# Layer-norm rows made by ScalarE from scale and offset columns in a mixed MLP, recurrence and expert kernel

### What is the reference?

```python
h = gelu(codebook[x] @ W1 + b1) @ W2 + b2              # 2048 tokens, width 256 -> 1024 -> 256
def _layernorm(x, axis=-1, eps=1e-05):
    m = jnp.mean(x, axis=axis, keepdims=True)
    v = jnp.var(x, axis=axis, keepdims=True)
    return (x - m) / jnp.sqrt(v + eps)
h = h + mingru_two_layers(_layernorm(h))               # two sequences of 1024
h = h + shared_geglu(n) + geglu_of_argmax_expert(n)    # n = _layernorm(h), 8 experts, fp32
```

### Which lines change?

Each normalised row was (x - mean) * rstd in one VectorE instruction; it becomes rstd * x + offset in one ScalarE instruction, with offset = -mean * rstd. GpSimd makes the offset in two more small instructions per block, and ScalarE waits for it. VectorE waits for an earlier offset before it writes over the moments. The places in the order change too: on ScalarE norm 1 stands after the high part of the same step, norm 2 of blocks 0 to 2 after the gates of its step, and that of block 3 at step 40, ahead of `x2_split_hi(2)`; VectorE had it at the start of step 41.

```diff
@@ -262,6 +264,9 @@
 
             g, layer = n // LAYERS, n % LAYERS
             return (2.0 if g else 1.0) / (STATE if layer else 1.0)
+
+
+        norms = ((1, 0), (1, 1), (2, 0), (1, 2), (2, 1), (1, 3), (2, 2), (2, 3))
 
         block = ctx.enter_context(nc.Block())
 
@@ -384,9 +389,15 @@
                     pool.wait_ge(pool_const, 3)
                 else:
                     pool.wait_ge(rstd_done, n)
+                    pool.wait_ge(offset_done, n)
                 pool.tensor_scalar(veps[:], mv[:, h * BT:(h + 1) * BT, 1], EPS, None, ALU.add).then_inc(veps_done, 1)
                 pool.wait_ge(veps_done, n + 1)
                 pool.tensor_tensor(rstd[:, n * BT:(n + 1) * BT], veps[:], mhalf[:], ALU.pow).then_inc(rstd_done, 1)
+                pool.tensor_scalar(less_mean[:], mv[:, h * BT:(h + 1) * BT, 0], -1.0, None, ALU.mult).then_inc(less_done, 1)
+                pool.wait_ge(rstd_done, n + 1)
+                pool.wait_ge(less_done, n + 1)
+                pool.tensor_tensor(offset[:, n * BT:(n + 1) * BT], less_mean[:], rstd[:, n * BT:(n + 1) * BT],
+                                   ALU.mult).then_inc(offset_done, 1)
 
             pool.wait_ge(qT_ps, 4)
             gather(2)
@@ -844,6 +855,17 @@
                 act.wait_ge(x_ps, i + 1)
                 act.activation(xTp[:, 0, :, :].rearrange("p k n -> p (k n)"), ps[:, FLIP, 0:D], ACT.Copy).then_inc(xT_hi, 1)
 
+            def normalise(which, b):
+                n = norms.index((which, b))
+                act.wait_ge(offset_done, n + 1)
+                if (which, b) == (1, BLOCKS - 1):
+                    act.wait_ge(zeroed, 16 * XT)
+                    act.wait_ge(y_zeroed, 16 * (XT - TILES))
+                for i in range(BT):
+                    m = n * BT + i
+                    act.activation(xn2[:, b * BT + i, :], res[:, b * BT + i, :], ACT.Identity, bias=offset[:, m:m + 1],
+                                   scale=rstd[:, m:m + 1]).then_inc(xn_done if which == 1 else xn2_done, 1)
+
             q_hi(0)
             act.wait_ge(small_land, 64)
             for c in range(AHEAD):
@@ -856,6 +878,10 @@
                 else:
                     shared_gelu(c)
                     shared_hi(c)
+                if c % HC == LAG + 1 and HC < c < MLP + HC:
+                    normalise(1, c // HC - 1)
+                if c == 40:
+                    normalise(2, 3)
                 if c in QT:
                     q_hi(QT[c])
                 if c in X1T:
@@ -868,6 +894,8 @@
                     act.wait_ge(dve_const, 1)
                 for u in UNIT.get(c, ()):
                     unit_gates(u)
+                if c in (24, 33, 38):
+                    normalise(2, (24, 33, 38).index(c))
                 if c in W2_PIECE:
                     w2_piece_hi(W2_PIECE[c])
                 if c in GRU_PIECE:
@@ -999,9 +1027,6 @@
                     dve.scalar_tensor_tensor(out=r, in0=ps[:, FLIP + n, :], scalar=1.0 / STATE, in1=r, op0=ALU.mult,
                                              op1=ALU.add).then_inc(state_taken, 1)
 
-
-            norms = ((1, 0), (1, 1), (2, 0), (1, 2), (2, 1), (1, 3), (2, 2), (2, 3))
-
             def row_stats(which, b):
                 n = norms.index((which, b))
                 for i in range(BT):
@@ -1016,21 +1041,12 @@
 
             def row_moments(which, b):
                 n = norms.index((which, b))
+                if n > 1:
+
+                    dve.wait_ge(offset_done, n - 1)
                 for i in range(BT):
                     dve.wait_ge(bn_done, BT * n + i + 1)
                     dve.bn_aggr(mv[:, n % 2 * BT + i, :], stats[:, i, :]).then_inc(mv_done, 1)
-
-            def normalise(which, b):
-                n = norms.index((which, b))
-                dve.wait_ge(rstd_done, n + 1)
-                if (which, b) == (1, BLOCKS - 1):
-                    dve.wait_ge(zeroed, 16 * XT)
-                    dve.wait_ge(y_zeroed, 16 * (XT - TILES))
-                for i in range(BT):
-                    m = n % 2 * BT + i
-                    dve.tensor_scalar(xn2[:, b * BT + i, :], res[:, b * BT + i, :], mv[:, m, 0:1],
-                                      rstd[:, n * BT + i:n * BT + i + 1], ALU.subtract, ALU.mult).then_inc(
-                                          xn_done if which == 1 else xn2_done, 1)
 
             def x1_split_lo(b):
                 for k in range(KD):
@@ -1170,13 +1186,9 @@
                     row_moments(1, b)
                 if after_down and b >= BLOCKS:
                     add_rows(b - BLOCKS)
-                if c % HC == LAG + 1 and HC < c < MLP + HC:
-                    normalise(1, b)
                 if c == 40:
                     state_rows(3)
                     row_stats(2, 3)
-                if c == 41:
-                    normalise(2, 3)
                 if c - 1 in X2T_END:
                     x2_split_lo(X2T_END[c - 1])
                 if c >= MLP:
@@ -1217,8 +1229,6 @@
                 if c in (22, 32, 36):
                     row_stats(2, (22, 32, 36).index(c))
                     row_moments(2, (22, 32, 36).index(c))
-                if c in (24, 33, 38):
-                    normalise(2, (24, 33, 38).index(c))
                 if c in W2_PIECE:
                     w2_piece_lo(W2_PIECE[c])
                 if c in GRU_PIECE:
```

More of the change, by code:

```diff
@@ L168, in build @@
         rstd = small("rstd", [P, 2 * TILES])
+        less_mean = small("less_mean", [P, BT])
+        offset = small("offset", [P, 2 * TILES])
         mhalf = small("mhalf", [P, BT])
@@ L220, in build @@
         acc_ps = sem("acc_ps"); acc_taken = sem("acc_taken"); bn_done = sem("bn_done"); mv_done = sem("mv_done")
-        veps_done = sem("veps_done"); rstd_done = sem("rstd_done"); xn_done = sem("xn_done"); xn2_done = sem("xn2_done")
+        veps_done = sem("veps_done"); rstd_done = sem("rstd_done"); less_done = sem("less_done"); offset_done = sem("offset_done"); xn_done = sem("xn_done"); xn2_done = sem("xn2_done")
         x1_ps = sem("x1_ps"); x1_hi = sem("x1_hi"); x1_lo = sem("x1_lo")
```

### What did one profiled run look like?

One profiled execution on the slowest core, in us unless ns is written; L12 is line 12 of the kernel. 1 busy time (PEld: TensorE's weight loads), 2 busy tenths in 40 slices (PEclk: granted clock), 3 DMA queues, 4 the chain that ended last, 5 costly groups with the idle time before them and its releaser, 6 DMA issues.

```text
span 531.3 us, 9447 instructions
## 1 busy us (share of the span) xinstructions
PE 502.0 (94%) x2928; PEld 437.7 (82%) x2929; DVE 320.8 (60%) x529; ACT 248.2 (47%) x378; POOL 74.7 (14%) x97
## 2 busy tenths in 40 slices
PE   8997998979999799999989899999999999999986
PEld 6896887858887688898878789898898988988855
DVE  2556677676467576848635577743855578373326
ACT  3765683554473256333424645624663555262211
POOL 5330030000000000000740001000100001000740
PEclk9998999998999999999999999999999999999988
DMA  4983012000000000400442167440446175300224
GB/s 129 369 263 143 1 39 80 0 1 1 1 1 2 1 0 1 159 1 1 168 152 81 31 254 267 137 159 30 178 163 212 35 262 184 113 20 20 85 75 158
DMA packets 20586, 52.81 MB, mean 99 GB/s; under 512 B 3280, under 2 KB 14544, under 8 KB 16592
## 3 DMA queue, kind: packets, MB, share of 16 engines
q0 software_dynamic: 5328, 28.32, 15.0%
q1 hardware_dynamic: 15232, 24.15, 13.1%
HBM read 41.71 MB, written 10.75 MB: 99 GB/s over the span
## 4 chain that ended last, share of the span: by engine, by line
PE 79%; DVE 9%; ACT 5%; issue 4%; DMA 1%; POOL 0%; DVEq 0%; POOLq 0%; ACTq 0%
PE ps L241 24%; PE ps L242 24%; PE ps L243 24%; PE ps L679 3%; PE ps L586 1%; DVE v_gate L1047 1%; DVE hs L1064 1%; DVE stats L1015 1%; DVE xn L1031 1%; ACT v_gate L819 1%; ACT t_gate L815 1%; DVE hT L950 1%; PE ps L601 1%; DVE v_gate L1050 1%; ACT a_gate L817 1%
## 5 line engine op out<-in xcount | busy, mean ns | idle before, releaser
L950 DVE TENSOR_TENSOR hT<-ps,hT 128x512 fp32r<-128x512 f32 x64 | 44.1, 689 | 55.9 <-ACT hT L754 34.1
L241 PE MATMUL ps<-w_slots,xTp 128*128 (+1 forms) x160 | 64.2, 401 | 1.4 <-issue 1.4
L243 PE MATMUL ps<-w_slots,xTp 128*128 (+1 forms) x160 | 62.5, 391 | 0.0
L242 PE MATMUL ps<-w_slots,xTp 128*128 (+1 forms) x160 | 62.3, 389 | 0.0
L1260 DVE TENSOR_TENSOR w_slots<-stage,w_slots 128x2048 f32 x24 | 54.9, 2292 | 11.9 <-ACT w_slots L890 11.4
L765 ACT ACTIVATE hT<-ps 128x512 fp32r<-128x512 f32 x32 | 19.2, 598 | 61.1 <-DVE ps L956 58.3
L956 DVE TENSOR_TENSOR ps<-ps,gelub 128x512 f32<-128x512 f32 x32 | 22.2, 695 | 41.8 <-PE ps L243 20.6
L241 PE MATMUL ps<-w_slots,gTp 128*128 (+1 forms) x160 | 46.8, 293 | 0.0
L752 ACT ACTIVATE ps<-ps,b 128x512 f32<-128x512 f32 x32 | 21.1, 661 | 52.4 <-PE ps L243 50.8
L243 PE MATMUL ps<-w_slots,gTp 128*128 (+1 forms) x160 | 45.3, 283 | 0.0
L242 PE MATMUL ps<-w_slots,gTp 128*128 (+1 forms) x160 | 45.2, 283 | 0.0
(11 more groups left out here) (179 smaller groups left out, 1282.9 us busy)
## 6 DMA issues: line engine op xcount, KB each, us to landing
stage<-ew_in POOLq DMA_DIRECT2D x18, 1024.0 KB, 5.2
stage<-ew_in SPq DMA_DIRECT2D x6, 1024.0 KB, 4.8
x_sorted<-zero_row SPq DMA_DIRECT2D x23, 128.0 KB
x_row<-x_sorted SPq DMA_DIRECT2D x21, 128.0 KB, 2.0
y_sorted<-y_row SPq DMA_DIRECT2D x20, 128.0 KB, 1.7
out_rows<-fetched SPq DMA_DIRECT2D x3, 512.0 KB, 3.0
first_stage<-tok_w_in SPq DMA_DIRECT2D x1, 1024.0 KB
first_stage<-tok_w_in SPq DMA_DIRECT2D x2, 512.0 KB
```

What stands on the lines that cost most here:

```text
L241: pe.matmul(dst, lhs_hi, rhs_hi, start=start, stop=False, skip_group_check=shares_bank)
L242: pe.matmul(dst, lhs_hi, rhs_lo, start=False, stop=False, skip_group_check=shares_bank)
L243: return pe.matmul(dst, lhs_lo, rhs_hi, start=False, stop=stop, skip_group_check=shares_bank)
L950: dve.tensor_tensor(hT[:, c % RING, 1, :], ps[:, bank, :], f32(hT[:, c % RING, 0, :]), ALU.subtract).then_inc(h_lo, 1)
```

### How long did it take before?

| | |
|---|---|
| median time, 3 runs | 530.65 us |
| the profiled execution's own time | 532.93 us |
| its span in the trace | 531.3 us |
| TensorE matmul busy | 502.0 us, 94% |
| VectorE busy | 320.8 us, 60% |
| ScalarE busy | 248.2 us, 47% |
| GpSimd busy | 74.7 us, 14% |
| chain that ended last | PE 79%, DVE 9%, ACT 5%, issue 4% |

### Did it help?

Change in run time: +1.6%.

The changed kernel takes 539.81 us (median of 10 runs, 537.06 to 542.15) against 530.46 us for the kernel before, run beside it. The ratio is 1.0159, with a 95% interval of 1.0124 to 1.0194: 8.4 us slower (0.0159 x 530.46); the two medians by themselves lie 9.35 us apart, which is within that interval. The forecast was 531.5 us and "no change that matters". The profiled execution took 540.09 us, its span is 538.1 us.

What follows compares the result with a forecast made beforehand. TensorE, 94% busy, was taken to set the end. The terms, 530.65 - 2.4 - 2.4 - 1.5 + 3.7 + 2.4 + 1.5, gave 531.95 us; with some loss hidden, 531.5 us was predicted, range 527.5 to 535.5.

Steps and rivals of the forecast that it cites:

- the last norm with its slow clock: Step 40: router products start 3.7 us late behind the last norm, and the clock costs about 2.4 us more.
- the norm at step 35: Step 35: transposes of norm 1 wait for gating, high part and four rows on ScalarE, about 1.5 us more.
- the norms at steps 11 and 19: Norm 1 on ScalarE at steps 11 and 19: the forecast's sum has no term for it.
- VectorE's relief: Steps 34 and 39: VectorE, freed of the rows, gives another 1.5 us or so.
- A norm on ScalarE at step 24: Step 24: rows start at 114.2 us behind the gates, saving 2.4 us of idling and 2.4 us of slow clock.
- The last norm delays the router products: Step 40: the norm ahead of block 2's high parts makes the router products start near 227.3, 3.7 us late.
- The slow clock behind that wait: Step 40: an idle time like the one at step 24 should cost the clock about 2.4 us too.
- Some of the loss should be hidden: Whole kernel: some loss overlaps other work, so the sum of 531.95 us becomes a forecast of 531.5 us.
- its strongest rival: Clock falls at step 35 and doesn't fully return at step 24: 536.3 us; slower by over 1% had chance 0.12.

### Why was the prediction wrong?

**The main cause of the slowdown** is the place of the last block's second norm in ScalarE's order. At step 40 it stands ahead of the high parts of block 2, and ScalarE waits there 3.15 us for GpSimd's offset and then works 2 us on the rows. TensorE, which needs the high parts for the router products, waits 4.51 us, and after that runs for more than 8 us at a granted clock of 0.50. From the transposes of block 2's rows to the router products of block 3 the kernel takes 22.15 us where it took 13.52: 8.6 us lost, while everything else between the first norm and those products nets a gain of 2.3 us. The kernel as a whole was measured 8.4 us slower. With this norm put behind the high parts, everything else as changed, the ratio fell from 1.0159 to 1.0025. With this norm alone moved in the kernel before, the kernel took 535.36 us against 527.44 (ratio 1.0125).

The forecast's terms add up to 1.3 us; the same terms in the traces add up to 6.3. Three of them make the difference: the last norm with its slow clock was put at 6.1 us and cost 8.6, the norm at step 35 was put at 1.5 and cost 3.1, and the norms at steps 11 and 19 were put at nothing and cost 1.3. VectorE's relief gave 0.5 us more than forecast.

Point by point:

- *A norm on ScalarE at step 24 starts as soon as the gates are done and gives back 2.4 us of waiting and 2.4 us of slow clock.* Right: TensorE's wait fell from 3.53 us to 1.38, the clock stayed at 1.00, and the way to the router products of block 0 was 4.74 us shorter. With this one norm moved alone it was 4.35 us shorter (2.15 of waiting, so some 2.2 of slow clock), and the kernel took 524.33 against 527.44 us.
- *The last norm delays the router products by 3.7 us.* Right in mechanism, and too small: they started 4.6 us late, and TensorE waited 4.51 us. Part of it is a slip (high parts that end at 226.6 us instead of 222.7 are 3.9 us late by the forecast's own figures). Four rows take 2.06 us on ScalarE, 0.49 us from one to the next, where the estimate took VectorE's figure, 0.4 us each. The offset ended at 219.91, 0.67 us after the power at 219.24, where 0.3 us had been put down.
- *The slow clock behind that wait costs 2.4 us, as at step 24.* This is the first step that failed. The price was copied from step 24, where a mean of 0.80 over 12 us had been read. That mean hides the shape: the clock there was at 0.50 too, but TensorE worked at it only from 118.31 to about 123.9 us, as the busy times before show (PE, PEld, DVE, ACT, POOL, granted clock, DMA):

```profile
118.00:123.00 5.00, 4.69 (x15) 4.08 (x16) 2.24 (x4) 2.19 (x5) 0.00 (x0) 0.50 0.00 0
123.00:124.00 1.00, 1.00 (x4) 0.74 (x3) 0.00 (x0) 0.97 (x2) 0.00 (x0) 0.54 0.00 0
124.00:127.00 3.00, 3.00 (x21) 2.69 (x20) 1.44 (x3) 1.01 (x2) 0.00 (x0) 1.00 0.00 0
```

At step 40 it worked at 0.50 from 224.89 to about 233.6 us, which cost 4.0 us. With the wait filled by extra products the clock stayed at 1.00 and the way to the router products of block 3 was 4.07 us shorter. Together with the wait the loss at step 40 was 8.6 us, not 6.1.

- *The transposes of norm 1 at step 35 wait about 1.5 us more.* This step failed too, by as much: the wait was 3.45 us against 1.00, so 2.45 more. The rows began 1.8 us later, counted from the start of TensorE's last run of products ahead of them, and took 2.06 us instead of 1.38. The clock then fell (a mean of 0.57 from 175 to 179 us, where it had stayed at 1.00 before), which the forecast had only as its strongest rival; behind the wait the way to block 1's transposes was 0.66 us longer.
- *The same move of norm 1 at steps 11 and 19 costs nothing.* The sum left it out without a reason, and it missed 1.31 us, all at a granted clock of 1.00. TensorE waits 0.5 us for ScalarE's rows ahead of either block's transposes, which it did not do for VectorE's. From the first of these transposes to the second it took 37.49 us instead of 36.18: 0.6 us went just behind the first, with a wait of 0.22 us for what is made from them, and 0.7 us at the second. With norm 1 back on VectorE it took 36.18 us again.
- *VectorE, freed at steps 34 and 39, gives 1.5 us.* It gave 2.0: TensorE reached its last run of products ahead of step 35's transposes 1.28 us earlier (43.47 us behind the router products of block 0 instead of 44.75), and 0.73 us came at step 39. The first is hidden in the changed kernel by the larger loss at step 35, and shows openly with norm 1 left on VectorE, where the same way was 1.26 us shorter.
- *Some of the loss should be hidden.* This was a hope without a row. In each of these places TensorE's next instruction in order was the one that waited.

The strongest way to the slow side was named as a fall of the clock at step 35 and no return at step 24. The clock did fall at step 35, but at step 24 it stayed up, and the slowdown came from step 40 instead.

The sum is +6.3 us from the first transposes of normalised rows to the last router products, while 8.4 us were timed (6.6 to 10.3 by the interval). Of the rest, 1.6 us lie in the expert stage of the one profiled execution, whose instructions are the same (300.78 us against 299.19); it had a granted clock of 0.97 from 300 to 360 us where before had 1.00. Whether the change brings that about was not tried. In the traces of the other kernels this part took 296.2 to 297.0 us, and the part ahead of the first of those transposes 48.6 to 51.8 us, so a microsecond or two of the times may not be the change's. Nor is it settled why the kernel with the norm put behind the high parts, with a sum 1.2 us shorter than before, was timed 1.3 us longer; its interval (0.9991 to 1.0059) doesn't quite reach the sum.

The Trainium skill has the price of the rows (ScalarE: Activation LUTs, "What ACT_TABLE_LOAD costs"): an activation takes 186 ns + 0.833 ns for each element of a row, each scale or bias that is a column of the tile adds about 93 ns, and neighbours overlap by 93 ns. With two columns and 256 elements that is an estimate of 585 ns for one and 492 ns from one to the next. The trace agrees: 585 to 601 ns, and 0.49 us.

The Trainium skill also calls ScalarE's queue strictly first in, first out (Perfetto Trace Analysis, "Tensor Engine Instruction (MATMUL, LD_WEIGHTS)"). The trace agrees: the high parts of block 2, whose transposes were started at 215.17, were not begun until 221.93, right behind the rows.

### What carries over to other kernels?

When work moves to another engine, price its place before its duration: what stands behind it in that engine's order, when its own input is ready, and whether TensorE needs what stands behind. Here four instructions of one kind saved over 4 us behind the gates of step 24 and cost 8.6 us ahead of the high parts of step 40. A wait of TensorE of several microseconds is to be counted with the slow clock after it, and as a range: behind a wait of 3.53 us the slow clock cost some 2.2 us, behind one of 4.51 us 4.0. A mean clock over a wide window hides how deep and how long a fall was. And a move to a slower instruction that seems to stand clear of TensorE still deserves a term: the two early norms cost 1.3 us.

### What did the runs show of the hardware that was not expected?

- How the clock answers to a wait isn't fixed by its length alone. After a wait of 1.38 us (step 24, after) it stayed at 1.00; after 3.45 us (step 35, after) TensorE worked at 0.50 for about 3.4 us, after 3.53 us (step 24, before) for 5.6, and after 4.51 us (step 40, after) for 8.7. One wait near 43 us, ahead of all that the change touches, was 1.66 to 1.68 us in three of the seven kernels, and the clock stayed at 1.00; in the other four it was 2.41 to 3.23 us, and the clock fell for some microseconds. But a fall also came with hardly a wait ahead of it: with three norms on ScalarE TensorE was busy for all of 14.52 us behind a wait of 0.45 us, at a granted clock of 0.88 (0.50 from 196 to 198 us), and the same instructions took 12.95 us before. That cost 1.6 us, and the other kernels don't show it.
- Sixteen extra products in the wait at step 40 gave back 3.5 us of measured time (ratio 1.0159 to 1.0093) and 4.07 us in the trace, by nothing but keeping TensorE busy; the wait for VectorE's low parts ended no earlier.
- Four activations of 128x256 with two columns took 2.06 us, and the four activations of 128x512 from PSUM without such columns that follow on the same engine (two of `xb_third`, two of `xlT`) 2.02 us, from 221.93 to 223.95: half the elements gave no saving.
